# QKV projections moved into the attention block, with 52 units of the first group's row maxima placed between them

### What is the reference?

```python
sa, ca, ga, sb, cb, gb = (silu(c) @ wmod).reshape(6, 512)
h = layernorm(x) * (1 + ca) + sa                 # x: [2048, 512], float32
q, k, v = split(h @ w_qkv + b_qkv, 3)            # 16 heads of 32
attn = einsum('hqd,hkd->hqk', q, k) / sqrt(32)
attn = softmax(where(causal, attn, -inf))
y = einsum('hqk,hkd->hqd', attn, v)
x = x + ga * (y @ w_out + b_out)
...
```

### What was edited?

The projections are written as `projections()` in the body of each engine of the attention block, with their tiles at fixed addresses and `phase_a` gone. Their own code is as before, with these differences, and some in the attention:

- SyncE loads group 0's q and k stacks for a chunk of tokens (six DMAs) as soon as the chunk's first q and k tiles are in DRAM, and the chunk's values later; 52 units of the maxima stand between the projections of chunks 1, 2 and 3 (14, 14 and 24), on TensorE after a projection unit, on VectorE after its split. The transposes of the next chunk, which share banks with the maxima, wait for these. The first row copy (`rows(0, 0)`) stands in chunk 3.
- The four later modulation vectors are made in chunks 0, 1 and 2 instead of chunk 3.
- The later groups' stacks are loaded from ScalarE's queue, from step 6 of the group before on, instead of SyncE's, from step 0 on.
- The fold of the sums is one DMA of 4 rows out and one back, where it was 128 rows out and four back; the spread is one DMA of four. The last fold is inverted after tile 4 of the first feed-forward chunk instead of 2 and used after tile 7 instead of 4, and SyncE makes the last spread after the first feed-forward chunk's loads.

```diff
-    AHEAD = 44
+    AHEAD = 52
...
+    ROWS_AT[0] = [x[:2] for x in UNIT[len(units(0, 0)):AHEAD] if x[2:] == (TC - 1, HG - 1, x[1])] + ROWS_AT[0]
...
+    MOD_AT = {(0, 9): 2, (0, 11): 3, (1, 10): 4, (2, 10): 5}
...
-    FOLD, TURN, SPREAD, SCALE, SEND = (COPIED + n for n in (1, 4, 3, 6, 7))
+    FOLD, TURN, SPREAD, SCALE, SEND = (COPIED + n for n in (1, 3, 3, 6, 6))
+    LOAD_AT = 6
...
+        FIRST_UNITS = {1: 14, 2: 14, 3: 24}
+        FIRST_AT = {}
+        for i, count in FIRST_UNITS.items():
+            slots = QK - 1 if i < NC - 1 else len(UNITS)
+            for at in range(slots):
+                done = sum(FIRST_UNITS[n] for n in range(1, i))
+                FIRST_AT[i, at] = UNIT[done + count * at // slots:done + count * (at + 1) // slots]
+        ROW_PLACE = 4
+        first_loaded = [sem(f"first_loaded{c}") for c in range(NC)]
+        v_first_loaded = [sem(f"v_first_loaded{c}") for c in range(NC)]
...
+                def load_first(i):
+                    cols = slice(i * C, (i + 1) * C)
+                    if i == 0:
+                        sp.wait_ge(w_lo_done, len(W_SLICES))
+                    sp.wait_ge(qk_out[0], 32 * i + 33)
+                    for stack, tile, parts in ((k_st[0], KT, (0, 1, 0)), (q_st[0], 0, (0, 0, 1))):
+                        for n, part in enumerate(parts):
+                            sp.dma_start(stack[n * HD:(n + 1) * HD, :, cols],
+                                         io["qk_parts"][tile, part].rearrange("(j d) s -> d j s", j=HG)[:, :, cols])\
+                              .then_inc(first_loaded[i], 16)
+                def load_values(i):
+                    for n in range(2):
+                        sp.wait_ge(v_out[n], 32 * i + 33)
+                    sp.dma_start(v_g[0][:, i * TC:(i + 1) * TC, :],
+                                 io["v_rows"][i * C:(i + 1) * C, 0:P].rearrange("(t p) d -> p t d", p=P))\
+                      .then_inc(v_first_loaded[i], 16)
+                def load_x(i):
...
+                def chunk(i, more):
+                    if more:
+                        sp.wait_ge(qkv_xn_done, i * TC + TC)
+                        load_x(i + 1)
+                    for kind, n in UNITS:
+                        if (kind, n) == UNITS[QK - 1]:
+                            load_first(i)
+                        if i and (kind, n) == UNITS[3]:
+                            load_values(i - 1)
+                        if kind == "qk":
...
             def fold(n):
                 sp.wait_ge(sums_copied, n + 2)
-                sp.dma_start(io["sums_row"][:, :], sums_sb[:, :]).then_inc(sums_out, 16)
+                sp.dma_start(io["sums_row"][:, :], sums_sb[0:P:HD, :]).then_inc(sums_out, 16)
                 sp.wait_ge(sums_out, 16 * n + 16)
-                for j in range(HG):
-                    sp.dma_start(folded[j * HD:(j + 1) * HD, :],
-                                 io["sums_row"][j * HD, :].rearrange("(i e) -> i e", i=HD)).then_inc(folded_loaded, 16)
+                sp.dma_start(folded[:, :], io["sums_row"].rearrange("j (i e) -> (j i) e", i=HD)).then_inc(folded_loaded, 16)
...
@@ -762,9 +480,9 @@
                 sp.dma_start(io["recip_row"].rearrange("j (i e) -> (j i) e", i=HD), folded[:, :]).then_inc(recip_out, 16)
                 sp.wait_ge(recip_out, 16 * n + 16)
                 sp.wait_ge(y_done, n + 1)
-                for j in range(HG):
-                    sp.dma_start(recip[j * HD:(j + 1) * HD, :], io["recip_row"][j, :].partition_broadcast(HD))\
-                      .then_inc(recip_loaded, 16)
+                sp.dma_start(recip[:, :],
+                             io["recip_row"].rearrange("j (a e) -> j a e", a=1).to_broadcast([HG, HD, C]))\
+                  .then_inc(recip_loaded, 16)
             def load_y(i):
...
             chunk(0, True, False)
+            spread(NG * NC - 1)
             for n in range(2):
                 sp.wait_ge(y_out[n], 8 * NG * NC)
...
                     if not last and o == 4:
                         add_bias(i + 1)
-                    if first and o == 6:
+                    if first and o == 9:
                         for n in OVER:
                             send(n)
...
+            def load(g, n):
+                s = g % 2
+                act.wait_ge(step_done, (g - 1) * NSTEP + NSTEP + PR)
+                if n == 6:
...
+                        if i in (1, 2) and n == 1:
+                            act.wait_ge(mod_done, i + 2)
+                            load_mod(i + 3)
+                        if not more and n == ROW_PLACE + 1:
+                            rows(0, 0)
+                        if more and n == QK - 1:
+                            modulate(i + 1)
...
             for at, (g, c, k) in enumerate(ROUND):
+                if at == 1:
+                    act.dma_start(k_st[1][ROWM:ROWM + 1, :, :], io["minus_unit"]).then_inc(units_loaded[1], 16)
                 exponentials(at, g, c, k)
+                if g + 1 < NG and LOAD_AT <= at - g * NSTEP < LOAD_AT + 7 * PACE and (at - LOAD_AT) % PACE == 0:
+                    load(g + 1, (at - g * NSTEP - LOAD_AT) // PACE)
                 if k == 0 and at:
...
@@ -1317,9 +1149,9 @@
                                 split_y(i + 1, k - 1)
                     if not first and o == 2:
                         tail_norm(i - 1, (0, 1))
-                    if first and o == 2:
+                    if first and o == 4:
                         invert_sums(NG * NC - 1)
-                    if first and o == 4:
+                    if first and o == 7:
                         scale_heads(NG * NC - 1)
                     if not last and o == NORM_AT:
...
+                def chunk(i, more):
+                    for at, (kind, n) in enumerate(UNITS):
+                        if kind == "qk":
...
+                                                    ALU.add).then_inc(v_evac, 1)
+                        if more and at < TC:
+                            statistics(i + 1, at)
+                        if more and at == TC + 1:
+                            normalize(i + 1)
+                        if (i, at) in MOD_AT:
+                            modulation(MOD_AT[i, at])
+                        maxima(FIRST_AT.get((i, at), []))
+                        if more and at in (QK + 1, QK + 2):
+                            split_h(i + 1, (0, 1) if at == QK + 1 else (2, 3))
...
-                    if unit[0] == AHEAD:
-                        pe.wait_ge(rest_loaded, 96)
+                    if g == 0 and (unit[0] == AHEAD or x[2:] == (0, 0, 0)):
+                        pe.wait_ge(first_loaded[x[1]], 96)
+                    if g == 1 and x[1:] == (0, 0, 0, 0):
+                        pe.wait_ge(units_loaded[1], 16)
                     if g and x[1:] == (0, 0, 0, 0):
...
-                if k == c == 0:
-                    pe.wait_ge(v_loaded[g % 2], g // 2 * 16 + 16)
+                if g == 0 and k == 0:
+                    pe.wait_ge(v_first_loaded[c], 16)
+                elif k == c == 0:
+                    pe.wait_ge(v_loaded[g % 2], (g - 1) // 2 * 16 + 16)
+                if at == 0:
+                    pe.wait_ge(v_evac, NC * TC + 2)
                 if k == 0:
...
+                def chunk(i, more):
+                    for u, (kind, n) in enumerate(UNITS):
+                        project(i, kind, n)
+                        if more and u == QK - 1:
+                            if i:
+                                pe.wait_ge(mx_free, MX0 + XR + unit[0])
+                            transposes(i + 1)
+                        if (i, u) == (1, 0):
+                            pe.wait_ge(masks_cut, 5)
+                        for x in FIRST_AT.get((i, u), []):
+                            if x[2:] == (0, 0, 0):
+                                pe.wait_ge(first_loaded[x[1]], 96)
+                            unit_scores(x)
+                        if not more and u == ROW_PLACE:
+                            rows(0, 0)
+                pe.wait_ge(masks_cut, 1)
+                transposes(0)
...
+                    chunk(i, i < NC - 1)
+            projections()
             pe.wait_ge(consts, 1)
-            pe.wait_ge(units_loaded, 32)
+            pe.wait_ge(units_loaded[0], 16)
+            pe.wait_ge(qk_evac, NC * QK + 2)
             for at, (g, c, k) in enumerate(ROUND):
                 todo = PLAN[at]
                 cut = [len(todo) * n // 4 for n in range(5)]
...
-        phase_a(nc, io, keep)
```

More of the change, by code:

```diff
@@ L588, in attention_and_feed_forward @@
         squares = sb("squares", 124928, [P, D])
+        w_stage = sb("w_stage", 0, [P, KT, 3 * D])
+        w_hi = sb("w_hi", 24576, [P, KT, 3 * D], F32R)
+        w_lo = sb("w_lo", 49152, [P, KT, 3 * D], F32R)
+        qkv_h_hi = sb("h_hi_a", 73728, [P, 2, KT, C], F32R)
+        qkv_h_lo = sb("h_lo_a", 90112, [P, 2, KT, C], F32R)
+        bias_v = sb("bias_v", 106496, [P, D])
+        mods = sb("mods", 108544, [P, 6, KT])
+        absg = sb("absg", 108640, [P, 2, KT])
```

(227 more changed lines are left out.)

467 lines of the change are left out of this document (107 added, 360 removed).

### What does the profiler show before the change?

How to read it: one execution, slowest core, us unless ns; L and a number is a source line. 1 busy time by engine, 2 the same in 40 slices (tenths; PEclk the granted TensorE clock), 3 DMA queues, 4 the chain that set the end, 5 groups by cost and what they waited for, 6 DMA issues and landing times.

```text
span 1142.4 us, 28878 instructions
## 1 busy us (share of the span) xinstructions
PE 1029.8 (90%) x12112; PEld 589.7 (52%) x12112; DVE 808.3 (71%) x1415; ACT 555.5 (49%) x1052; POOL 254.4 (22%) x246
## 2 busy tenths in 40 slices
PE   3999975899999999998999899986998899899896
PEld 2888862456444454444545455443654555465354
DVE  6665665798678877787878675235678777877765
ACT  4221210665765667664676566653255234424533
POOL 0000000000232111143211410002433623543443
PEclk8999995799999999998999999998999999999999
DMA  9333259341124511066120311032001201200000
GB/s 315 120 126 129 83 166 191 84 113 32 53 75 120 156 46 56 28 169 169 47 68 21 108 38 60 20 112 83 5 6 38 75 1 38 73 0 0 16 22 37
DMA packets 57166, 88.48 MB, mean 77 GB/s; under 512 B 11218, under 2 KB 30162, under 8 KB 56914
## 3 DMA queue, kind: packets, MB, share of 16 engines
q1 hardware_dynamic: 48148, 59.85, 17.7%
q0 software_dynamic: 5296, 20.06, 5.7%
q10 hardware_dynamic: 3600, 6.82, 2.0%
HBM read 58.52 MB, written 28.18 MB: 76 GB/s over the span
## 4 chain that ended last, share of the span: by engine, by line
PE 58%; ACT 8%; DVE 7%; DMA 5%; issue 4%; POOL 2%; SPq 1%; DVEq 0%; ACTq 0%; POOLq 0%
PE mx_ps L1382 9%; PE sc_ps L1434 9%; PE y_ps L1456 9%; PE sum_ps L1468 8%; PE d_ps L1517 4%; PE d_ps L1518 4%; PE f_ps L1486 3%; ACT q_st L989 3%; PE acc_ps L1535 2%; PE acc_ps L1537 2%; PE acc_ps L1536 2%; ACT prob L1000 2%; DMA sums_row<-sums_sb 2%; DVE gu L1251 1%; PE a_ps L1517 1%
## 5 line engine op out<-in xcount | busy, mean ns | idle before, releaser
L1164 DVE TENSOR_REDUCE max_part<-mx_ps 128x1 f32<-128x512 f32 (+3 forms) x640 | 367.5, 607 | 109.9 <-PE mx_ps L1387 52.4
L1000 ACT ACTIVATE prob<-sc_ps 128x512 f32<-128x512 f32 (+3 forms) x640 | 306.1, 533 | 195.7 <-PE sc_ps L1434 107.0
L1382 PE MATMUL mx_ps<-k_st,q_st 96*32 96x512 f16 (+3 forms) x2560 | 244.6, 365 | 29.3 <-DMA q_st<-qk_parts 16.6
L1251 DVE SCALAR_TENSOR_TENSOR gu<-d_ps,sc,gu 128x512 f32<-128x512 f32 x264 | 191.5, 748 | 69.9 <-PE d_ps L1518 66.7
L1434 PE MATMUL sc_ps<-q_st,k_st 97*32 97x512 f16 (+3 forms) x2560 | 193.2, 352 | 11.0 <-ACT q_st L989 8.9
L1456 PE MATMUL y_ps<-prob,v_g 128*32 128x512 f32 (+3 forms) x1280 | 149.8, 534 | 2.4 <-ACT y L1011 2.2
L1382 PEld LDWEIGHTS mx_ps<-k_st,q_st 96*32 96x32 f16 x2560 | 81.4, 97 | 135.8 <-DVE max_part L1164 69.2
L1468 PE MATMUL sum_ps<-prob,ones 128*32 128x512 f32 (+3 forms) x1280 | 149.4, 533 | 0.0
L1031 ACT ACTIVATE gu<-a_ps,sc 128x512 f32<-128x512 f32 x88 | 60.4, 687 | 167.2 <-PE a_ps L1518 134.4
L1517 PE MATMUL d_ps<-h_hi_c,w_gu 128*128 128x512 f16 x264 | 103.3, 391 | 26.2 <-DVE gu L1251 25.4
L1434 PEld LDWEIGHTS sc_ps<-q_st,k_st 97*32 97x32 f16 x2560 | 74.1, 98 | 73.9 <-ACT prob L1000 24.3
(11 more groups left out here) (150 smaller groups left out, 1478.9 us busy)
## 6 DMA issues: line engine op xcount, KB each, us to landing
packed<-in_packed POOLq DMA_DIRECT2D x24, 352.0 KB, 3.8
qk_parts<-qs SPq DMA_DIRECT2D x32, 256.0 KB, 2.1
mod_w<-in_wmod ACTq DMA_DIRECT2D x6, 1024.0 KB, 7.0
k_st<-qk_parts SPq DMA_DIRECT2D x9, 512.0 KB, 5.7
q_st<-qk_parts SPq DMA_DIRECT2D x9, 512.0 KB, 5.0
v_rows<-vf SPq DMA_DIRECT2D x16, 256.0 KB, 2.0
v_g<-v_rows SPq DMA_DIRECT2D x4, 1024.0 KB, 5.7
sums_row<-sums_sb SPq DMA_DIRECT2D x16, 256.0 KB, 5.2
```

What stands on the lines that cost most here:

```text
L1000: nc.scalar.activation(prob[:, at % PR, j, lo(c, k):C], sc_ps[entry[0] % BR][:, lo(c, k):C], ACT.Exp).then_inc(prob_ready, 1)
L1164: nc.vector.reduce_max(max_part[:, t * HG + j, b:b + 1], mx_ps[n % XR][:, 0:bank_width(c, t, b)], X)\
L1251: nc.vector.scalar_tensor_tensor(out=gu[:, o % 2, s, :], in0=d_ps[n % DB][:, :], scalar=sc_gu[:, s * IT + o, k:k + 1], in1=gu[:, o % 2, s, :],
L1382: last = nc.tensor.matmul(mx_ps[bank][strip, 0:w], q_st[s][0:ROWM, j, q0 + m * HD:q0 + (m + 1) * HD], k_st[s][0:ROWM, j, b * C:b * C + w], ...
```

### How fast was the old version?

| | before |
|---|---|
| median of 3 runs | 1142.49 us (1140.27 to 1146.62) |
| profiled execution, its own time | 1144.21 us |
| its span in the trace | 1142.4 us |
| mean granted TensorE clock | 0.963 |
| TensorE matmul busy | 1029.8 us, 90% |
| VectorE busy | 808.3 us, 71% |
| ScalarE busy | 555.5 us, 49% |
| a maximum on VectorE (640 of them), mean | 607 ns |
| TensorE's longest wait, first maxima for group 0's stacks, ending at 182.3 us | 16.6 us |
| SyncE's fold of the sums: median from issue to landing, sums out | 5.2 us |
| a DMA issue on ScalarE's queue in the first 3 us | 0.40 to 0.45 us, two larger ones 1.54 us together |
| a product of the modulation on VectorE (four per vector) | 0.69 us |

### What happened to the run time?

Change in run time: -1.5%.

| | before | changed |
|---|---|---|
| median | 1141.38 us (1140.24 to 1146.62) | 1126.65 us (1122.64 to 1129.74) |
| ratio | | 0.9846, 95% interval 0.9811 to 0.9882 |
| profiled execution, its own time | 1144.21 us | 1129.74 us |
| its span in the trace | 1142.4 us | 1127.6 us |
| mean granted TensorE clock | 0.963 | 0.982 |

What follows compares the result with a forecast made beforehand. TensorE was taken as the limit through the projections (busy 104.81 of 105 us), then stopped for the stack loads. Gains 17 + 4 + 8 + 5 - 3 = 31 us gave 1111 us, range 1097 to 1125.

Steps and rivals of the forecast that it cites:

- 21 us up to the first copy of y: From projections into the first attention rounds: first score 17 us earlier, near 189 us, and 4 us more from the rounds after.
- the old gap: Between last projection and first score, 40.2 us: stacks land 16.6 us late, then only 44 units, clock 0.59, VectorE full.
- 10 us for local holds by VectorE: Among the projections: VectorE has room on average but locally holds TensorE, through maxima, transposes and modulation; cost 10 us.
- 0.25 us for a unit: Among the projections: TensorE's estimated time per unit at full clock with its masks; 52 units add 13 us.
- 4 us from the full clock in the first rounds: First attention rounds: 4 us gained from the full clock and from the 8 units taken out of them.
- The later terms: After the first rounds: 8 us from feed-forward and 5 us from folds, less 3 us for issues and slower start.
- 8 us from the first feed-forward chunk: First feed-forward chunk: the 7.1 us stop behind VectorE's wait for y's columns should go, with its clock loss; 8 us.
- 5 us from the folds: Waits on maxima: smaller folds on a queue without stack loads should save some 5 us.
- 3 for ScalarE's issues and a slower start: Issues on ScalarE and a slower start of the kernel: a cost of about 3 us.
- The strongest contrary case: VectorE delays every unit among projections, adding 40 us; ScalarE's stack loads delay exponentials: about 1152 us; slower: 0.03.

### Why the prediction had the direction right and the gain about twice too large

The kernel went from 1141.38 to 1126.65 us, ratio 0.9846 (0.9811 to 0.9882); 1111 us were forecast. The main cause of the gain is not the merge of the projections into the attention block but what the change does later: with the one-DMA folds, the last spread behind feed-forward's loads and the later groups' stacks on ScalarE's queue, and the projections left in their own block, the kernel took 1129.03 us, 11.8 us less than before. The merge adds 2.4 us by medians and some 6 us by the ratios. It was forecast at 21 us up to the first copy of y, and the traces show 0.2 us there, because what it saves at the old gap it gives back at the heads of the chunks, in the units themselves (1.3 us of it a later start) and just after the first score: about 8, 6 and 7 us more than forecast, as the next paragraphs work out.

**The old gap was read rightly.** Before, TensorE stood 16.6 us for group 0's stacks, then made 44 units of maxima at a granted clock of 0.59 in the stretch from 190 to 200 us (of the two levels, 1.2 and 2.4 GHz, it was mostly at the lower), and the first score came 40.2 us after the last projection. VectorE, said to be full in these 40.2 us, was full in that stretch only; over the whole it was busy 22.8 us. In the changed kernel the stacks are there in time, and TensorE works at the full clock from 140 to 210 us.

**The term "10 us for local holds by VectorE" was mis-sized; it measured about 18.** This is the step of the prediction that failed, together with the next two. The reasons given with it (a modulation before a split, maxima after splits, transposes after maxima) left out the link that made it long: SyncE asks for the x of the next chunk only behind the last value store of the chunk before, and VectorE meets that wait ahead of its maxima. Before the change VectorE waited for x too, 3.7 us, and it cost nothing, for TensorE needed nothing that stood behind it. In the changed kernel VectorE waits 7.8 us for x, TensorE 10.5 us for maxima and 3.0 us for the low parts of h, and after a stop a projection takes 4.29 or 5.37 us at a granted clock of 0.57 or 0.50, and not 2.95. The Trainium skill, page "TensorE: Matmul & The Clock Gate", section "Architectural detail: the array is 16× 32×32, not 1× 128×128", says that ScalarE and VectorE take their queues strictly in order; the trace agrees: the maxima were ready to be read, and VectorE, idle for 2.5 us, read none until the statistics had their x at 72.18 us.

With only the x load moved ahead of the last stores the kernel took 1115.76 us, its first score at 190.9 us and not 202.6. With only the modulation moved ahead of the value units it took 1112.56 us, first score at 190.5 us. With both it took 1107.8 us, first score at 184.8 us, clock full from 60 to 200 us. So the holds at the chunk heads, waits and the clock lost after them, cost 17.8 us up to the first score (by medians the whole kernel took 18.9 us less), and the modulation and the x load are two links of one chain, neither the cause by itself.

**The term "0.25 us for a unit" was too small.** In chunks 2 and 3 two units between projections take 0.39 to 0.55 us, and the projection after them 2.95 us where an undisturbed one takes 2.74 (two value units in 5.47 us): with the 0.21 us that the projection takes more and some 0.05 us between them that is 0.33 us for a unit in chunk 2 and 0.41 late in chunk 3. With both holds out of the way the first score still came 19.1 us after the old end of the projections, with a start some 1.3 us later in it; 13 were forecast.

**The term "4 us from the full clock in the first rounds" had the wrong sign.** Forecast were 4 us less; from first score to first copy of y it was 18.2 us before and 21.4 us in the changed kernel. The store and load of the gate rows, the scales and the first packed weights used to run in the old gap; now they run under the first rounds. The DMA engines are full from 205 to 212 us, and then TensorE, VectorE and ScalarE all stop for 3.0 to 5.9 us, the granted clock falling to 0.83 in the stretch from 210 to 220 us. With these loads held back by ten rounds the distance was 15.8 us, 2.4 less than before the change, so by these traces the forecast gain was there in part and the stop outweighed it. TensorE then stopped for 3.5 us at about 252 us, and the time was 1129.96 us. What the engines lack in such a stop stays open.

**The later terms were right in kind and somewhat small in sum.** Forecast were 8 us from the first feed-forward chunk and 5 us from the folds, less 3 for ScalarE's issues and a slower start. The traces show 14.6 us for these 10: 7.5 us in feed-forward (377.2 to 369.7 us) and 7.1 us between the first copy of y and feed-forward (541.1 to 533.9 us), while the first projection began 1.3 us later. TensorE's longest stop in the first feed-forward chunk fell from 7.1 to 1.9 us: SyncE had made the last spread ahead of the next load of y's columns, and VectorE waited 6.4 us for them. At the fold near 520 us the wait of TensorE for maxima fell from 5.2 to 3.4 us. Which part of the 7.1 us belongs to the smaller folds and which to moving the stacks' loads was not told apart. The Trainium skill, page "DMA: Bandwidth & Descriptors", section "Issuing engines are not separate DMA queues", says that transfers run on the same 16 DMA engines whichever engine issues them; no run here shows what the other queue is worth by itself.

**The strongest contrary case** (VectorE delays every unit, 1152 us) had the mechanism, in order and late, but at two chunk heads only: within a chunk VectorE kept up with two maxima for each projection, and TensorE was busy 57.8 us of the 60 from 140 to 200 us. Its other half, stack loads on ScalarE's queue that delay exponentials, does not show: TensorE's waits for exponentials between the first copy of y and feed-forward came to 1.8 us before and after.

### What carries over to other kernels?

Before work is put among other work on an engine that takes its queue in order, go through what stands ahead of it in that queue and what each of those waits for: a wait that cost nothing, here 3.7 us for x, becomes the critical path once something urgent stands behind it. Average room (VectorE 64 us busy of 105) says nothing of this. And ask what used to hide in the gap that is closed: here a handful of loads moved from an idle stretch to one in which TensorE was nearly always busy.

### What did the runs show of the hardware that was not expected?

In the changed kernel the DMA engines were full for 7 us while they moved 98 GB/s, 62% of their time with the first packed weights and their scales on GpSimd's queue, 40% with the transfers of SyncE, a 4 KB store of gate rows in 4-byte pieces among them. At the end of it three compute engines stopped for 3.0 to 5.9 us with nothing in the program to release them. With these loads held back by ten rounds that stop was gone, and TensorE stopped for 3.5 us at about 252 us. Where a 128-wide float32 projection follows a pair of 32-column float16 units, it took about 0.2 us more than behind another projection, 2.95 against 2.74 us.
